# Every engine's order of work given as a plain list, with another start-up order, and a negation folded into the exponential

### What does this kernel compute?

```python
h = tok(x)                      # 14 x 14 patches of 16 x 16 x 3, times W, plus bias, class token, positions: 197 x 192
def attn(x):                    # 8 heads of 96
    q, k, v = x @ w_q, x @ w_k, x @ w_v
    logits = q @ k.T * 96 ** -0.5 + pos_bias(rel_emb)     # distances clipped at 99
    return softmax(logits) @ v @ w_o
h = h + attn(layernorm(h))
def ffn(x):                     # a second attention, 12 heads of 64, with gates
    q, k, v = split(x @ qkv_w + qkv_b)
    q, k = layernorm(q) * q_norm_w + q_norm_b, layernorm(k) * k_norm_w + k_norm_b
    o = softmax(q * 64 ** -0.5 @ k.T) @ v
    gates = ...                 # 2 shared heads, the best 2 of 10 routed heads
    return (gates * o) @ proj_w + proj_b
h = h + ffn(layernorm(h))
```

### What was edited?

The number tables and the sort are gone. Each of the five engines gets its order as a plain list, and so do the heads. The set of pieces of work is the same; the orders differ all over. In the start-up: TensorE now runs `warm_up2` ahead of `tok:0.0`, and `turn_rel` between the two `tok` pieces of image 0, and it puts `score:a0.0` and `score:a0.1` among the four `v1` pieces; before, all of `v1` and four pieces of `qk1` came ahead of the first score. SyncE's first loads become pieces of the list: patch weights, image 0, w_q, relative distances, positions, w_v, w_k; before it was patch weights, image 0, positions, relative distances, w_v, w_q, w_k. VectorE extends the distances ahead of the second half of `new_h` and of all of `w1_low`. GpSimd scales head a0.0 ahead of `w2_low:0.0`, not behind it.

The second part concerns the first attention. VectorE wrote logits and their maximum, and one more small instruction negated the maximum. Now it writes negated logits and their minimum, which is the negated maximum, and ScalarE's exponential multiplies its input by -1. The small instruction, its semaphore and a wait are gone (64 times in all).

```diff
-A_AT = [-3.041, -0.771, 0.273, 1.83, 2.687, 4.799, 4.831, 6.098]
-F_AT = [28.334, 28.335, 29.49, 29.491, 31.634, 31.635, 33.901, 33.902, 36.091, 36.092, 37.789, 37.79]
-A_AT_OF = {
-    1: {
-        "a": [-1.011, 0.341, 1.971, 3.497, 3.54, 5.332, 6.418, 7.138],
...
-FILLS_AT = {
-    "tok": [-179.346, -147.076],
-    "x1t": [-91.579],
-    "v1": [-64.832, -55.452, -51.426, -47.062],
-    "qk1": [-24.783, -19.408, -14.224, -7.88, -1.387, 1.377],
-    "out": [13.794, 13.818],
-    "x2t": [16.428],
-    "qk2": [17.03, 17.567, 18.037, 19.262, 19.767, 21.914],
-    "v2": [20.821, 22.914, 29.478, 31.128],
-    "ft": [27.808, 27.934, 29.183, 30.275, 34.574, 37.178],
-    "proj": [44.603, 45.621],
-}
...
-HEADS_ON_PE = {
-    "a": {"turn_p": 3.684, "mix": 4.602, "score": -0.022},
-    "f": {"turn_p": 2.665, "mix": 4.502, "score": 0.409},
-}
...
-HEADS_ON_POOL_OF = {
-    ('a', 0): {
-        "scale": [-3.222, -0.008, 0.093, 0.919, 2.895, 1.467, 1.695, 1.306],
-    },
...
-ACT_AT = {
-    "v_copy": [-61.983, -35.629],
-    "split_hi1": [-87.287],
-    "qk_copy": [-34.444, -30.569, -21.156, -11.06, -7.661, 0.901],
-    "x_thirds": [-136.897],
...
-DVE_AT = {
-    "new_h": [-186.204, -179.682],
-    "normalise1": [-152.729],
-    "split_lo1": [-132.464],
-    "v_copy": [-98.221, -96.784],
...
-PE_ONCE = {
-    "project_first": [292.286],
-    "warm_up2": [-138.279],
-    "turn_rel": [-128.398],
-    "warm_up3": [-64.901],
-}
-ACT_ONCE = {
-    "w1_high": [-104.695, -83.456, -72.315],
-    "w2_high": [-28.28, -14.408, 3.876, 10.437],
-}
-DVE_ONCE = {
-    "sum_distances": [-191.398, -154.767],
-    "extend_distances": [-139.194],
-    "w1_low": [-159.389, -117.626, -105.973],
-    "head_means": [-28.287, 1.019, 8.024],
-    "w2_twice": [1.289],
-    "w2_low": [5.98, 9.819],
-}
-SP_ONCE = {
-    "write_distances": [-139.854],
-    "load_w2": [-81.647, -57.624],
-    "read_distances": [-76.501],
-    "load_bqk": [23.52],
-    "load_wo": [25.446],
-    "load_biases": [14.375],
-    "load_wp": [25.823],
-}
-POOL_ONCE = {
-    "centre": [-84.806, -58.068, 4.752, 5.814, 10.02, 14.001],
-    "w2_low": [-26.681, -16.059],
-}
...
+FILLS = ("tok", "x1t", "v1", "qk1", "out", "x2t", "qk2", "v2", "ft", "proj")
...
+PE_WORK = """
+warm_up2:0.0 tok:0.0 turn_rel:0.0 tok:0.1 x1t:0.0 warm_up3:0.0 v1:0.0 qk1:0.0 qk1:0.1 v1:0.1 score:a0.0 v1:0.2
+score:a0.1 qk1:0.2 qk1:0.3 v1:0.3 qk1:0.4 score:a0.2 qk1:0.5 score:a0.3 score:a0.4 turn_p:a0.0 score:a0.5
+turn_p:a0.1 turn_p:a0.2 mix:a0.0 score:a0.6 turn_p:a0.3 turn_p:a0.4 mix:a0.1 score:a0.7 mix:a0.2 tok:1.0 tok:1.1
+turn_p:a0.5 mix:a0.3 turn_p:a0.6 mix:a0.4 turn_p:a0.7 mix:a0.5 mix:a0.6 mix:a0.7 x1t:1.0 out:0.0 v1:1.0 out:0.1
+qk1:1.0 qk1:1.1 v1:1.1 score:a1.0 x2t:0.0 score:a1.1 v1:1.2 qk2:0.0 qk2:0.1 qk2:0.2 qk1:1.2 qk2:0.3 turn_p:a1.0
+qk2:0.4 qk2:0.5 score:a1.2 v1:1.3 turn_p:a1.1 v2:0.0 qk1:1.3 qk1:1.4 score:a1.3 score:a1.4 v2:0.1 mix:a1.0
...
+ft:6.4 turn_p:f6.2 score:f6.6 turn_p:f6.3 mix:f6.0 turn_p:f6.4 x2t:7.0 ft:6.5 score:f6.8 turn_p:f6.5 qk2:7.0
+qk2:7.1 turn_p:f6.6 score:f6.10 mix:f6.2 turn_p:f6.7 qk2:7.2 qk2:7.3 qk2:7.4 qk2:7.5 mix:f6.4 mix:f6.6 v2:7.0
+turn_p:f6.8 v2:7.1 turn_p:f6.9 turn_p:f6.10 v2:7.2 turn_p:f6.11 mix:f6.8 mix:f6.10 proj:6.0 proj:6.1 ft:7.0
+ft:7.1 score:f7.0 ft:7.2 v2:7.3 score:f7.2 ft:7.3 ft:7.4 turn_p:f7.0 turn_p:f7.1 score:f7.4 ft:7.5 turn_p:f7.2
+turn_p:f7.3 score:f7.6 turn_p:f7.4 turn_p:f7.5 mix:f7.0 score:f7.8 turn_p:f7.6 mix:f7.2 turn_p:f7.7 score:f7.10
+turn_p:f7.8 mix:f7.4 mix:f7.6 turn_p:f7.9 turn_p:f7.10 turn_p:f7.11 mix:f7.8 mix:f7.10 project_first:0.0
+proj:7.0 proj:7.1
+"""
...
+ACT_WORK = """
+x_thirds:0.0 w1_high:0.0 w1_high:0.1 w1_high:0.2 split_hi1:0.0 qk_copy:0.0 qk_copy:0.1 v_copy:0.0 w2_high:0.0
+qk_copy:0.2 qk_copy:0.3 w2_high:0.1 v_copy:0.1 exps:a0.0 exps:a0.1 exps:a0.2 qk_copy:0.4 pt_copy:a0.0 exps:a0.3
+exps:a0.4 qk_copy:0.5 pt_copy:a0.1 ctx_copy:a0.0 pt_copy:a0.2 exps:a0.5 x_thirds:1.0 exps:a0.6 pt_copy:a0.3
+w2_high:0.2 exps:a0.7 ctx_copy:a0.1 pt_copy:a0.4 pt_copy:a0.5 ctx_copy:a0.2 ctx_copy:a0.3 pt_copy:a0.6
+ctx_copy:a0.4 pt_copy:a0.7 ctx_copy:a0.5 ctx_copy:a0.6 ctx_copy:a0.7 split_hi1:1.0 w2_high:0.3 qk_copy:1.0
...
+DVE_WORK = """
+new_h:0.0 sum_distances:0.0 sum_distances:0.1 extend_distances:0.0 w1_low:0.0 new_h:0.1 w1_low:0.1
+normalise1:0.0 split_lo1:0.0 w1_low:0.2 v_copy:0.0 head_means:0.0 v_copy:0.1 maxes:a0.0 maxes:a0.1 recip:a0.0
+maxes:a0.2 recip:a0.1 maxes:a0.3 recip:a0.2 recip:a0.3 maxes:a0.4 w2_twice:0.0 maxes:a0.5 recip:a0.4
+head_means:0.1 maxes:a0.6 recip:a0.5 maxes:a0.7 recip:a0.6 recip:a0.7 new_h:1.0 new_h:1.1 w2_low:0.0
...
+POOL_WORK = """
+rsqrt1:0.0 centre:0.0 centre:0.1 scale:a0.0 w2_low:0.0 scale:a0.1 scale:a0.2 scale:a0.3 scale:a0.4 centre:0.2
+centre:0.3 scale:a0.5 scale:a0.6 w2_low:0.1 scale:a0.7 rsqrt1:1.0 centre:0.4 centre:0.5 rsqrt2:0.0 scale:a1.0
...
+SP_WORK = """
+first_tok:0.0 load_x:0.0 first_wq:0.0 first_rel:0.0 first_pos:0.0 first_wv:0.0 first_wk:0.0 write_distances:0.0
+load_w2:0.0 read_distances:0.0 load_w2:0.1 load_x:1.0 load_wp:0.0 load_biases:0.0 load_wo:0.0 load_bqk:0.0
+load_x:2.0 load_x:3.0 store:0.0 load_x:4.0 store:1.0 load_x:5.0 load_x:6.0 store:2.0 load_x:7.0 store:3.0
+store:4.0 store:5.0 store:6.0 store:7.0
+"""
...
-def in_order(table, of, heads, heads_of, once):
-
-    items = [(at, what, img, i) for img in range(IMAGES) for what, places in placed(img, table, of).items()
-             for i, at in enumerate(places)]
-    for head in HEADS:
-        own = heads_of.get((head.kind, head.img), {})
-        for what, lag in heads.get(head.kind, {}).items():
-            if head.first or what not in PAIRED:
-                items.append((head.at + (own[what][head.i] if what in own else lag), what, head.n, 0))
+def in_order(work):
+
+    items = []
+    for word in work.split():
+        what, of = word.split(":")
+        if of[0] in "af":
+            name = Head(of)
+            items.append((what, HEAD[name.kind, name.img, name.i].n, 0))
+        else:
+            img, i = [int(n) for n in of.split(".")]
+            items.append((what, img, i))
+    return items
...
+            def load_tok():
+
+                for half in range(2):
+                    sp.dma_start(wtok_rows[:, half, :], tok_w[half * 96:(half + 1) * 96, :]).then_inc(s_wload, 16)
+
+            def load_pos():
+
+                sp.wait_ge(s_ident, N_ZEROED_EARLY)
+                for t in range(TILES):
+                    sp.dma_start(posb[0:KEYS[t], t, :], pos[TOKENS[t], :]).then_inc(s_pos, 16)
+                    sp.dma_start(h0[0][1 - t:KEYS[t], t, :], row(tok_b).to_broadcast([HALF, DIM])).then_inc(s_pos, 16)
+                sp.dma_start(h0[0][0:1, 0, :], cls).then_inc(s_pos, 16)
+
...
-                elif img < LAST:
-                    q_full(sp, (img, "tok", 1))
-                    load_x(img + 1)
+                elif what == "first_tok":
+                    load_tok()
+                elif what == "first_pos":
+                    load_pos()
+                elif what == "first_rel":
+                    load_rel()
+                elif what in FIRST_W1:
+                    load_w1(FIRST_W1.index(what))
+                else:
+                    if img > 0:
+                        q_full(sp, (img - 1, "tok", 1))
+                    load_x(img)
...
                 if user and user.att:
-                    pe.wait_ge(s_logit, attention_heads_before(user.n + 1))
+                    pe.wait_ge(s_max, user.n + 1)
...
                     a = prob[n % 4][:, r, 0:SEQ] if head.att else bank_s[n % BANKS_S][0:ROWS, r * COLS:r * COLS + SEQ]
                     ins = nc.scalar.activation(prob[n % 4][:, r, 0:SEQ], a, ACT.Exp,
                                                bias=negmax[n % 4][:, r:r + 1],
+                                               scale=-1.0 if head.att else 1.0,
                                                accum_out=psumr[n % 4][:, r:r + 1])
...
                         ins = nc.vector.tensor_tensor_reduce(
                             prob[n % 4][:, r, 0:SEQ], bank[0:ROWS, r * COLS:r * COLS + SEQ],
-                            dist[0:ROWS, head.i, (1 - r) * ROWS:(1 - r) * ROWS + SEQ], 1.0, -3.0e38, ALU.add, ALU.max,
-                            nm[:, 2 + r:3 + r])
-                    ins.then_inc(s_logit, 1)
-                    dve.wait_ge(s_logit, attention_heads_before(n + 1))
-                    nc.vector.tensor_scalar(nm[:, 0:TILES], nm[:, 2:4], -1.0, None, ALU.mult).then_inc(s_max, 1)
+                            dist[0:ROWS, head.i, (1 - r) * ROWS:(1 - r) * ROWS + SEQ], -1.0, 3.0e38, ALU.add, ALU.min,
+                            nm[:, r:r + 1])
+                    ins.then_inc(s_max, 1)
                 else:
```

(142 more changed lines are left out.)

851 lines of the change are left out of this document (137 added, 714 removed).

### What did one profiled run look like?

One profiled execution on the slowest core, in us unless ns is written; L12 is line 12 of the kernel. 1 busy time (PEld: TensorE's weight loads), 2 busy tenths in 40 slices (PEclk: granted clock), 3 DMA queues, 4 the chain that ended last, 5 costly groups with the idle time before them and its releaser, 6 DMA issues.

```text
span 590.1 us, 12005 instructions; the slowest of 8 cores (586.6 to 590.1 us)
## 1 busy us (share of the span) xinstructions
PE 553.8 (94%) x3894; PEld 478.1 (81%) x3894; DVE 375.8 (64%) x1289; ACT 409.8 (69%) x1248; POOL 260.4 (44%) x240
## 2 busy tenths in 40 slices
PE   4875889999999999999999999999999999999687
PEld 4775878887899877988898778988899888977565
DVE  1644767876686658655785657676676668658650
ACT  2246846987678767787858867778767778885382
POOL 3006434743383327432563336333472349446341
PEclk8795999999999999999999999999999999999696
DMA  8799530030004000040003000030000000000000
GB/s 156 146 117 197 124 81 1 3 81 1 2 6 87 2 2 1 2 92 1 1 3 81 12 1 2 11 82 1 2 2 11 2 1 2 11 2 2 11 2 10
DMA packets 26718, 19.93 MB, mean 34 GB/s; under 512 B 10694, under 2 KB 26075, under 8 KB 26465
## 3 DMA queue, kind: packets, MB, share of 16 engines
q1 hardware_dynamic: 26657, 19.17, 16.5%
HBM read 17.75 MB, written 1.41 MB: 32 GB/s over the span
## 4 chain that ended last, share of the span: by engine, by line
PE 81%; ACT 5%; DVE 4%; POOL 3%; DMA 3%; issue 2%; SPq 2%; ACTq 0%; DVEq 0%
PE bank_q L1405 18%; PE bank_t L1544 9%; PE bank_q L1476 8%; PE bank_c L1559 7%; PE bank_s L1533 7%; PE bank_s L1522 7%; PE bank_q L1383 6%; PE bank_c L1570 6%; PE bank_q L1412 5%; PE bank_q L1494 5%; PE bank_q L1485 3%; ACT ximg L1706 2%; ACT prob L1669 2%; DMA ximg<-in_x 1%; DMA late<-in_L_ffn_wg_w 1%
## 5 line engine op out<-in xcount | busy, mean ns | idle before, releaser
L2117 POOL TENSOR_TENSOR prob<-prob,rec 99x394 f32<-99x394 f32 x160 | 145.9, 916 | 212.4 <-DVE rec L2013 132.4
L1678 ACT ACTIVATE probt<-bank_t 99x396 f32<-99x396 f32 x160 | 77.7, 502 | 31.4 <-PE bank_t L1544 30.6
L1669 ACT ACTIVATE prob<-bank_s,negmax 99x197 f32<-99x197 f32 x192 | 79.5, 429 | 19.0 <-DVE negmax L1999 18.4
L2111 POOL TENSOR_TENSOR ss<-ss,eps_pow 99x12 f32<-99x12 f32 x32 | 73.8, 2313 | 42.7 <-DVE ss L1909 42.5
L1544 PEld LDWEIGHTS bank_t<-ident,prob 99*99 99x99 f32 x640 | 73.9, 170 | 14.0 <-issue 6.5
L1544 PE MATMUL bank_t<-ident,prob 99*99 99x99 f32 x640 | 82.5, 259 | 2.5 <-POOL prob L2117 2.5
L1999 DVE TENSOR_REDUCE negmax<-bank_s 99x2 f32<-99x394 f32 x96 | 51.6, 563 | 33.9 <-PE bank_s L1533 33.3
L1669 ACT ACTIVATE prob<-prob,negmax 99x197 f32<-99x197 f32 x128 | 57.3, 452 | 9.3 <-DVE negmax L1995 8.9
L1989 DVE CUSTOM_DVE_ANT_0 prob<-bank_s,dist 99x197 f32<-99x197 f32 x128 | 41.1, 359 | 24.3 <-PE bank_s L1522 16.4
L1657 ACT ACTIVATE late<-bank_q,aff 128x198 f32<-128x198 f32 x96 | 44.3, 520 | 14.9 <-PE bank_q L1485 14.6
L1559 PE MATMUL bank_c<-probt,values 99*96 99x198 f32 (+1 forms) x256 | 53.7, 334 | 0.5 <-ACT probt L1678 0.5
(11 more groups left out here) (143 smaller groups left out, 1283.7 us busy)
## 6 DMA issues: line engine op xcount, KB each, us to landing
ximg<-in_x SPq DMA_DIRECT2D x24, 196.0 KB, 4.1
ximg<-in_x SPq DMA_DIRECT2D x24, 189.0 KB, 4.8
qk<-in_L_ffn_qkv_w SPq DMA_DIRECT2D x1, 1152.0 KB, 12.6
dist<-dist_ext SPq DMA_DIRECT2D x7, 148.0 KB, 7.4
bqk<-in_L_ffn_qkv_b SPq DMA_DIRECT2D x1, 594.0 KB
out<-h1b SPq DMA_DIRECT2D x8, 74.2 KB
out<-h1b SPq DMA_DIRECT2D x8, 73.5 KB
dist<-in_L_tok_W SPq DMA_DIRECT2D x2, 288.0 KB, 4.0
```

The lines of the kernel that those rows point to most:

```text
L1669: ins = nc.scalar.activation(prob[n % 4][:, r, 0:SEQ], a, ACT.Exp, bias=negmax[n % 4][:, r:r + 1], accum_out=psumr[n % 4][:, r:r + 1])
L1678: nc.scalar.activation(probt[n % PROBTS][:, :, :].rearrange("p a n -> p (a n)"), bank_t[n % BANKS_T][0:ROWS, 0:2 * COLS], ACT.Copy).then_i ...
L2111: nc.gpsimd.tensor_tensor(b, a, eps_pow[0:ROWS, 0:n], ALU.pow).then_inc(done, 1)
L2117: nc.gpsimd.tensor_tensor(pr, pr, rec[n % 4][:, :].unsqueeze(2).to_broadcast([ROWS, TILES, SEQ]), ALU.mult).then_inc(s_prob, 1)
```

### How fast was the old version?

| what | before |
| --- | --- |
| median of 3 runs | 591.38 us (590.68 to 591.55) |
| the profiled execution's own time | 591.95 us |
| span of its slowest core (core 1) | 590.1 us |
| spans of all cores | 586.6 to 590.1 us |
| mean granted TensorE clock of the cores | 0.962 to 0.974 |
| PE busy (matmul) | 553.8 us, 94% |
| ScalarE / VectorE / GpSimd busy | 409.8 / 375.8 / 260.4 us |
| PE busy in the first 120 us | 95.9 us |
| PE busy from 540 to 590 us | 39.9 us |
| granted clock in 12 to 20 us, and in 48 to 56 us | 0.50 |

### What was expected?

The prediction took TensorE as the bound in the middle, with gains only at the start (5 us) and end (2 us): 7 us of 591.4, so 584.5 us, with a range of 577.5 to 590.5 us.

### What happened to the run time?

The changed kernel takes 573.61 us (median of 6 runs), the kernel before 591.11 us in the runs beside them. In some runs, whatever the kernel, the four cores of one die are several per cent slower at a lower clock; the medians given here are over all runs, while the ratios and their intervals leave such runs out.

What follows compares the result with a forecast made beforehand.

Steps and rivals of the forecast that it cites:

- The middle was called full: Middle of the run: TensorE busy in all 80.00 us from 120 to 200 us, so no order can win much.
- The end was sized at 2 us: Last 50 us, 10 of them idle on TensorE: a better interleaving takes perhaps 2 us.
- The start was sized at 5 us: First 120 us, 24 of them idle on TensorE: overlapping gains from warm-up, distances and GpSimd's order, together 5 us.
- The second warm-up in the wait for the first image: Start: warm-up inside TensorE's 7.2 us wait holds the clock for most of the patch pieces, about 2 us.
- The distances turned earlier: Start: loads of the second weights come some 4 us earlier; ScalarE, stuck behind them, had let TensorE stand 6.3 us.
- the strongest way to the other side: Start: later positions and w_v delay layer normalisation and v1, clock falls, middle gets idle time; about 594 us; slower: 0.09.
- The negation was called off the path: First attention: the small VectorE instruction, 64 times and busy in two thirds of the 80 us, is off TensorE's path.

### Why the prediction had the direction right and the size wrong

The time fell from 591.1 to 573.6 us, and 584.5 had been forecast with 577.5 as the lowest. The main cause is the new order of the pieces after the start-up. With all new orders and the negation kept, the kernel took 578.9 us, 2.2% less than before, of the 3.1% that the whole change gave. To place the gain, work is counted by giving each matmul its usual distance to the next. By that count the saturated middle got 8.2 us shorter (6.4 with the negation kept), and the last stretch 7.3, as TensorE no longer lost its clock near the end. The start gave the remaining 3.0 us. With the negation put back it was 0.7 us slower than before; with the old start-up order and everything behind it new, it still gave 2.6 us and the kernel took 572.8 us, no slower than the full change.

**The middle was called full, and this was the first step that failed.** The prediction read TensorE as busy in 80.00 of 80 us and gave the middle nothing. Matmul records overlap, so a busy time of 100% hides gaps: from 120 to 500 us the busy time went from 378.02 to 379.65 us, but the matmuls in it from 2,751 to 2,801. The Trainium skill, page "Perfetto Trace Analysis", section "Identifying the Most-Contended Engine", says that matmul busy share is a poor measure of the distance to the limit and points to the weight loads' busy share. Here that share rose from 86.2% (327.50 of 380 us) to 88.3% (335.58), so the trace agrees.

One part of those gaps is a cost of neighbours. With ten pairs of equal mix pieces (a mix piece multiplies probabilities by values) parted again, the same stretch of work took 3.1 us longer, 0.31 us for each; in the pair shown in the trace TensorE had no idle time, and the same 24 matmuls took 2.92 us for 2.60. The old order had 3 such pairs side by side in the whole list, the new one 15. More generally, changes into, out of or between the shapes with 64 rows or 64 columns of weights fell in the middle from 156 to 126; parting the ten pairs added 20 of them. At the 3.1 us that those 20 cost, 30 fewer would be worth about 4.6 us of the 8.2, which is an estimate. Another part looks like short waits for other engines: at the changes from one shape to another, the distance above what each such change usually takes fell from 4.2 to 1.0 us, and it stayed at 0.8 with the pairs parted and was 1.7 with the negation put back. No run isolates that part.

**The end was sized at 2 us and gave 7.3.** The prediction saw idle time there and priced only that, and its 2 us were about right for it: in the last 12 us of work TensorE's idle time fell from 8.0 to 5.4 us. The other 4.7 us came with the clock, whose mean in that stretch was 0.82 before and 1.00 after. In the old order the last qk2 piece of the last image stood behind v2 and mix pieces, so the variance, a 3.7 us power on GpSimd and a 1.8 us normalisation came late. TensorE stood 2.5 us for them, with idle time on either side, and the granted clock then fell: it was 0.56 from 550 to 555 us, 0.50 from 555 to 560, and 0.50 once more from 575 to 580. With the old end put back into the changed kernel it took 582.1 us; the last 12 us of work needed 37.0 us, as before (36.9), not 29.6, and from 540 to 550 us TensorE ran 33 matmuls instead of 65. That run put back the whole old end on four engines, so the part of the late qk2 piece in it is read from the trace and not isolated. The term that was left out is the clock: the prediction counted it at the start but not at the end, although the page showed two sixes there.

**The start was sized at 5 us and gave 3.0, little of it by the new start-up order.** The second warm-up in the wait for the first image was to keep the clock for the patch pieces, for 2 us. It did so for the first piece, in 6 of the 8 cores (2.36 us), but the second then stood behind a long wait and ran at the lower clock in all of them (3.6 to 4.1 us). So the two took 6.0 to 8.0 us, and 5.7 to 7.0 before. The distances turned earlier were to shorten the 6.3 us wait for a copy behind the second weights; that wait is down to 0.5 us, as named.

But the path named as the strongest way to the other side was real too. The positions, now behind w_q and the distances in the queue, landed at 24.4 us, TensorE stood 9.4 us for VectorE's sum behind them, and the clock was 0.50 after it. That path was overpriced: the middle, which it was to spoil, did not suffer. With the positions loaded first again the wait was 4.8 us, the lead after the start 5.2 us and the kernel took 570.0 us, 0.7% of before's time less. With the old order on every engine up to the end of image 0's first attention the lead was still 2.6 us. So the new start-up order is worth about 0.4 us as it stands and about 3 us with the positions first, not 5; the rest of the lead comes from the pieces behind it and, for 0.6 us, from the negation left out.

**The negation was called off the path, and with the new order it isn't.** Left out with all old orders, it moved the time by 0.2% (590.8 us). Put back with all new orders, the kernel took 578.9 us, 5 us more. Most of it, 3.7 us, is lost in the start. The new order puts the first heads beside GpSimd's 2.6 us instruction on the weights, and there one negation took 2.60 us instead of 0.17; ScalarE's queue passed the delay on and TensorE waited 3.6 us, where it waits 0.5 us without the negation. In the kernel before one negation was held up as well, for 1.79 us, and cost next to nothing. The count of 64 small instructions said nothing about this: by the traces, the price was set by what stood behind the one that was held up. Where the other 1.8 us are lost, in the middle, stays open. The two parts of the change are not a sum of two prices.

The forecast's own sum, 7 us off 591.4, is 584.4 us and not 584.5, which changes nothing.
